# Attention scores of the first decoder layer: from zero-padded keys on 128 partitions to 32 partitions a head, four heads in one burst

## The chip, the cores and the metric

The kernel runs on one core of a Trainium2 chip. The metric is the device time of one execution in microseconds (us); lower is better. TensorE is called PE here, VectorE DVE, ScalarE ACT, GpSimdE POOL, and SyncE, which issues the DMAs, SP.

## The reference, cut to what matters

The program is a decoder of two layers on 8 sequences of 512 tokens and width 512: attention, a gelu over a context, a mixture of 64 experts, a second attention, a cross attention and a gated layer. The change is in the first attention, which has 16 heads of 32 dimensions:

```python
qkv = x @ w_attn.T + b_attn
q, k, v = jnp.split(qkv, 3, axis=2)                 # 16 heads of 32
att = jnp.einsum('bhid,bhjd->bhij', q, k) / jnp.sqrt(jnp.float32(hd))
S = jax.nn.relu(att[:, 0])                          # head 0 is the gate of all heads
...                                                 # a running sum FF of S over the rows
att = att - FF[:, None]                             # and only the ~100 smallest FF of a row are kept
y = jax.nn.softmax(att, axis=-1) @ v
```

All of it is float32. The causal mask makes row tile t (128 rows) need only its first (t+1)*128 columns.

## The kernel before

The first layer's attention (`pruned_attention_stage`) takes one sequence at a time, in two blocks, each of which ends when all engines are done with it.

The first block, `between_heads`, ends the sequence before (its "tail": output projection, norms, context, router, shared expert) and starts the next. The start projects q, k and v in twelve steps (`project` on PE, `drain_projection` on ACT, each four PE products of 512 columns). It computes the gate scores of head 0 (L248), and from them on DVE the 101 smallest values a row by repeated MAX8 and MATCH_REPLACE8 (L323, L324). A fixed string of letters sets the order of tail and start on every engine. A k projection is drained by four ACT instructions of 32 partitions (L223). Each writes one head into its own 128-partition slab of `kpad`; the other 96 partitions of a slab are zero from a memset at the start of the program (L162). So the product of q (all four heads of a group, 128 partitions) with a slab gives one head's scores.

The second block, `heads`, has 32 units for a sequence: 4 groups g of four heads, 4 row tiles t, and 2 pairs of heads p, in this order. A unit takes these steps, and every engine runs its steps in a fixed order:

- PE, scores (L381): two products of (t+1)*128 columns into banks 0 and 1, or 2 and 3 for the odd unit. They wait until DVE has read the unit two back (`scores_out`).
- DVE (L420): adds the bias and keeps the row minimum, once for each head; then the reciprocal of the row sums of the unit before (L427).
- ACT (L447): the exponential, once for each head.
- POOL (L472): multiplies both heads by the reciprocal.
- PE, three units later (LAG = 3): transposes of 128x128 (L406), head 0 into bank 4 and head 1 into bank 5. They wait for POOL and for the copies of the unit before.
- DVE (L435) and ACT (L456): copy bank 4 and bank 5 out.
- PE (L394): four products of 32 output partitions with v, once for each of the four key tiles of a finished group, between the transposes of the next group.

A product in float32 stands in the trace as two MATMUL records, each after a load of the stationary operand (LDWEIGHTS, row PEld). A transpose has one.

Of the kernel before, what the change touches and what calls it, by code (L numbers as in the profile page):

```python
# [54 lines left out]
def pruned_attention_stage(nc, A, scr, cst, trips):  # L55
# [5 lines left out]
    with ExitStack() as ctx:  # L61
# [22 lines left out]
        xT = sb("xT", [P, NC, S])  # L84
        yT = sb("yT", [P, NC, S])
        qT = sb("qT", [P, NC, S])
        kpad = sb("kpad", [P, H, S])
        v = sb("v", [P, NT, D])
        bias = sb("bias", [P, NT, S])
        probs = sb("probs", [P, 4, 2, S])  # L90
# [42 lines left out]
        with nc.Block() as block:  # L133
            @block.sync
            def _(sp):
                sp.dma_start(w_qkv[:, :, :], A["w_qkv0"].rearrange("(c p) n -> p c n", p=P)).then_inc(setup_in, 16)
                sp.dma_start(b_qkv[:, :], A["b_qkv0"]).then_inc(setup_in, 16)
                sp.dma_start(b_proj[:, :], A["b_proj0"].rearrange("(a n) -> a n", a=1).to_broadcast([P, D]))\
                    .then_inc(setup_in, 16)

                sp.wait_ge(setup_pool, 4)
                sp.dma_start(scr["slots"][1:E * CAP + 1, :].rearrange("(e n) o -> e (n o)", n=CAP),
                             work[0:E, 0:CAP]).then_inc(setup_slots, 16)
                sp.dma_start(scr["slots"][0:1, :], work[0:1, 0:1]).then_inc(setup_slots, 16)
                for j in range(NJ):
                    sp.dma_start(scr["rows"][T + j * P:T + (j + 1) * P, :], x2w[:, 0, :]).then_inc(setup_slots, 16)
                    sp.dma_start(scr["acc"][T + j * P:T + (j + 1) * P, :], x2w[:, 0, 0:D]).then_inc(setup_slots, 16)
                sp.wait_ge(setup_slots, (2 + 2 * NJ) * 16)

            @block.gpsimd  # L150
            def _(pool):
                pool.iota(tok[:, :], pattern=[[P, NT]], base=-S, channel_multiplier=1,
                          allow_small_or_imprecise_dtypes=True).then_inc(setup_pool, 1)
                pool.iota(slot1[:, :], pattern=[[CAP, E]], base=1, channel_multiplier=0,
                          allow_small_or_imprecise_dtypes=True).then_inc(setup_pool, 1)
                pool.iota(work[:, 0:CAP], pattern=[[1, CAP]], base=T, channel_multiplier=0,
                          allow_small_or_imprecise_dtypes=True).then_inc(setup_pool, 1)
                pool.memset(x2w[:, 0, :], 0.0).then_inc(setup_pool, 1)

            @block.vector  # L160
            def _(dve):
                dve.memset(kpad[:, :, :], 0.0)  # L162
                dve.memset(gelu_out[:, :], 0.0)
                dve.memset(ctx_rows[:, :], 0.0)
                dve.memset(run[:, 0, :], 0.0)
                dve.memset(idx[:, :], 4 * E * CAP)
                dve.wait_ge(setup_in, 3 * 16)

                dve.tensor_scalar(b_qkv[:, 0:NC], b_qkv[:, 0:NC], QSCALE, None, ALU.mult)
# [44 lines left out]
        def drain_projection(act, j):  # L214
            kind, i = PROJ[j]
            act.wait_ge(proj_full, j + 1)
            src = bank[j % 2]
            if kind == "q":
                last = act.activation(qT[:, i, :], src[:, :], ACT.Identity, scale=QSCALE, bias=b_qkv[:, i:i + 1])
            elif kind == "k":  # L220
                for h in range(HG):
                    r = slice(h * DH, (h + 1) * DH)
                    last = act.activation(kpad[r, i * HG + h, :], src[r, :], ACT.Identity,  # L223
                                          bias=b_qkv[r, NC + i:NC + i + 1])
            else:
                last = act.activation(v[:, i, :], src[:, :], ACT.Copy)
            last.then_inc(proj_drained, 1)
# [7 lines left out]
        def gate_pe(pe):  # L235
            pe.wait_ge(loaded, 16)
            for step in range(GATE_STEPS):
# [4 lines left out]
                if step == 1:  # L242

                    pe.wait_ge(proj_drained, 2)
                    for t in range(NT):
                        if t >= 2:
                            pe.wait_ge(gate_relu, t - 1)
                        pe.matmul(bank[2 + t % 2][:, 0:width(t)], qT[:, 0, t * P:(t + 1) * P],  # L248
                                  kpad[:, 0, 0:width(t)], start=True, stop=True).then_inc(gate_full, 1)
                if step == 3:  # L250

                    pe.wait_ge(gate_masked, 2 * NT)
# [106 lines left out]
        def heads(b, first=False):  # L359
# [3 lines left out]
            with nc.Block() as block:  # L363
# [9 lines left out]
                @block.tensor  # L373
                def _(pe):
                    for n in range(N + LAG + NT):
                        if n < N:
                            g, t, p = UNITS[n]
                            if n >= 2:
                                pe.wait_ge(scores_out, 2 * (n - 1))
                            for hh in range(2):  # L380
                                mm = pe.matmul(bank[2 * (n % 2) + hh][:, 0:width(t)], qT[:, g, t * P:(t + 1) * P],  # L381
                                               kpad[:, HG * g + 2 * p + hh, 0:width(t)], start=True, stop=True)
                            mm.then_inc(scores_full, 1)
                        m = n - LAG
                        if m >= PER_G and m % PER_G < NT:

# [1874 lines left out]
```

## Time and profile before

| | us |
|---|---|
| median of 3 runs | 5323.14 (5321.99 to 5323.77) |
| the profiled execution | 5323.47 |
| its span in the trace | 5321.7 |
| PE busy | 4279.8 (80%) |
| DVE busy | 3086.4 (58%) |
| POOL busy | 2229.8 (42%) |
| ACT busy | 2153.1 (40%) |

The span is the time from the first to the last instruction. Busy times overlap, and a share of the whole span says little of one stage: the first attention ends at 1917 us, and the change touches only that part. The clock of PE is granted by the chip at one of two levels, 1.2 or 2.4 GHz; the column PEclk of a stretch is its mean (1.00 is 2.4 GHz throughout).

### The profile page before, as it was taken

Reading aid. Unit: us, or ns where it says so; the run is one execution under the profiler, and the core shown is the slowest. Engines: PE = TensorE matmul, PEld = TensorE weight load, DVE = VectorE, ACT = ScalarE, POOL = GpSimd, SP = SyncE. Lnnn points to the kernel's source line nnn. Section 1 sums busy time; section 2 is a strip of 40 time slices with the busy share of each in tenths; the row PEclk is TensorE's granted clock in tenths of the full one; section 3 lists DMA queues with packets and bytes.
Section 4 is the critical chain, followed back from the end, with each engine's and each line's share of the span. In section 5 each row is a group of like instructions: output and inputs, shape, how many; then the busy total and the mean of one; then the engine's idle time right before and its main releaser. Section 6 shows DMA issues by size and latency. Waiting matters only on the chain. (4 is left out here: it accounts for less than half of the span.)

```text
span 5321.7 us, 64601 instructions
## 1 busy us (share of the span) xinstructions
PE 4279.8 (80%) x19937; PEld 2594.0 (49%) x19937; DVE 3086.4 (58%) x7266; ACT 2153.1 (40%) x4699; POOL 2229.8 (42%) x1929
## 2 busy tenths in 40 slices
PE   5878778787877659999998678878787787867998
PEld 2444434444444348888887344444443444433443
DVE  6465564756647336666665355455554555546775
ACT  2332414334143225555554345354452544523332
POOL 1433324343233446666665234143341524422443
PEclk8989999999999879999999899999899998988999
DMA  2000000000000048778786312122131221302110
GB/s 80 9 28 17 26 19 17 27 8 27 25 18 27 9 130 231 226 232 233 227 230 172 109 33 70 55 49 72 28 79 53 51 65 29 85 21 107 64 52 18
DMA packets 247644, 406.99 MB, mean 76 GB/s; under 512 B 49754, under 2 KB 115482, under 8 KB 247426
## 3 DMA queue, kind: packets, MB, share of 16 engines
q1 hardware_dynamic: 209538, 332.95, 20.3%
q0 software_dynamic: 37888, 71.49, 5.9%
q8 instruction: 94, 1.54, 0.1%
q14 instruction: 124, 1.02, 0.1%
HBM read 255.13 MB, written 82.07 MB: 63 GB/s over the span
## 5 line engine op out<-in xcount | busy, mean ns | idle before, releaser
L1529 POOL TENSOR_TENSOR l_probs<-l_probs,l_rsum 128x1024 f32<-128x1024 f32 x256 | 484.0, 1893 | 368.1 <-DVE l_rsum L1482 365.9
L919 PE MATMUL moe_bank<-moe_rowsT_part,moe_gu_part 128*128 128x256 f32 x4608 | 571.8, 285 | 11.6 <-DVE moe_rowsT_part L1028 7.5
L919 PEld LDWEIGHTS moe_bank<-moe_rowsT_part,moe_gu_part 128*128 128x128 f32 x4608 | 562.6, 193 | 28.5 <-issue 27.0
L381 PE MATMUL l_bank<-l_kpad,l_qT 128*128 128x128 f32 (+3 forms) x1024 | 329.2, 451 | 142.2 <-PEq L742 142.2
L472 POOL TENSOR_TENSOR l_probs<-l_probs,l_rsum 128x256 f32<-128x256 f32 (+3 forms) x256 | 318.4, 1253 | 294.6 <-DVE l_rsum L427 294.6
L1475 DVE TENSOR_REDUCE l_nmax<-l_psum 128x2 f32<-128x1024 f32 x256 | 313.1, 1223 | 179.4 <-PE l_psum L1435 176.9
L1504 ACT ACTIVATE l_probs<-l_psum,l_nmax 128x512 f32<-128x512 f32 x512 | 347.4, 685 | 165.3 <-DVE l_nmax L1475 162.9
L447 ACT ACTIVATE l_probs<-l_probs,l_nmax 128x384 f32<-128x384 f32 (+3 forms) x512 | 282.9, 554 | 296.2 <-DVE l_nmax L420 296.2
L420 DVE CUSTOM_DVE_ANT_0 l_probs<-l_bank,l_bias 128x384 f32<-128x384 f32 (+3 forms) x512 | 230.7, 488 | 220.1 <-PE l_bank L381 220.0
L1464 PE MATMUL l_psum<-cst_ident,l_probs 128*128 128x128 f32 x2048 | 296.9, 282 | 49.7 <-ACT l_pT L1514 41.6
L919 PE MATMUL moe_bank<-moe_dn_part,moe_hid_part 128*128 128x512 f32 x1152 | 281.0, 397 | 66.6 <-POOL moe_hid_part L1106 58.6
L1464 PEld LDWEIGHTS l_psum<-cst_ident,l_probs 128*128 128x128 f32 x2048 | 228.4, 143 | 211.9 <-issue 99.1
L354 POOL DMA_INDIRECT scratch_slots<-l_tok,l_idx x288 | 282.2, 980 | 109.1 <-issue 84.8
L1106 POOL TENSOR_TENSOR moe_hid_part<-moe_hid,moe_hid_part 128x256 fp32r<-128x256 f32 x192 | 317.2, 1742 | 0.0
L1028 DVE TENSOR_TENSOR moe_gu_part<-moe_w_gu,moe_gu_part 128x1536 fp32r<-128x1536 f32 x128 | 276.6, 2161 | 42.4 <-ACT moe_gu_part L992 42.0
L1093 POOL DMA_INDIRECT moe_rows<-scratch_rows,moe_gidx x128 | 160.4, 1253 | 302.5 <-DVE moe_gidx L1056 273.5
L381 PEld LDWEIGHTS l_bank<-l_kpad,l_qT 128*128 128x128 f32 x1024 | 176.1, 205 | 201.8 <-issue 179.1
L919 PEld LDWEIGHTS moe_bank<-moe_dn_part,moe_hid_part 128*128 128x128 f32 x1152 | 212.3, 189 | 122.7 <-issue 80.5
L1308 PE MATMUL l_psum<-l_xT,l_w_qkv 128*128 128x512 f32 x512 | 239.6, 604 | 23.8 <-DVE l_q_low L1328 14.1
L406 PE MATMUL l_bank<-cst_ident,l_probs 128*128 128x128 f32 x1280 | 205.7, 283 | 51.6 <-DVE l_pT L435 30.9
L1490 DVE COPY l_pT<-l_psum 128x512 f32<-128x512 f32 x256 | 175.1, 684 | 124.0 <-PE l_psum L1464 124.0
L210 PE MATMUL l_bank<-l_xT,l_w_qkv 128*128 128x512 f32 x512 | 228.5, 598 | 22.5 <-DMA l_xT<-in_xT 22.5
(264 smaller groups left out, 8663.0 us busy)
## 6 DMA issues: line engine op xcount, KB each, us to landing
moe_w_gu<-in_w_gate SPq DMA_DIRECT2D x64, 768.0 KB, 9.9
moe_w_gu<-in_w_up SPq DMA_DIRECT2D x64, 768.0 KB, 12.1
moe_w_dn<-in_w_down SPq DMA_DIRECT2D x64, 768.0 KB, 6.5
l_q_stack<-l_q_high SPq DMA_DIRECT2D x256, 64.0 KB, 2.0
l_k_stack<-l_k_high SPq DMA_DIRECT2D x256, 64.0 KB, 2.0
l_k_stack<-l_k_low SPq DMA_DIRECT2D x256, 64.0 KB, 2.0
l_q_stack<-l_q_low SPq DMA_DIRECT2D x256, 64.0 KB, 2.0
scratch_rows<-l_x2w SPq DMA_DIRECT2D x8, 1152.0 KB, 4.9
```

The lines of the kernel that those rows point to most:

```text
L354: pool.indirect_dma_start(out=scr["slots"][:, :], out_offset=bass.IndirectOffsetOnAxis(ap=idx[:, k:k + 1], axis=0), in_=tok[:, k // TOPK:k ...
L381: mm = pe.matmul(bank[2 * (n % 2) + hh][:, 0:width(t)], qT[:, g, t * P:(t + 1) * P], kpad[:, HG * g + 2 * p + hh, 0:width(t)], start=True, ...
L447: act.activation(pr, pr, ACT.Exp, scale=-1.0, bias=nmax[:, n % 4, hh:hh + 1], accum_out=psums[:, n % 4, hh:hh + 1]).then_inc(exp_done, 1)
L472: pool.tensor_tensor(pr, pr, rsum[:, n % 4, :].rearrange("p (h a) -> p h a", a=1) .to_broadcast([P, 2, width(t)]), ALU.mult).then_inc(prob ...
L919: mm = pe.matmul(out, left(a).bitcast(F32R), right(b).bitcast(F32R), start=(first and k == 0), stop=(last and k == len(TERMS) - 1))
L1028: return dve.tensor_tensor(rest.bitcast(F32R), whole, high, ALU.subtract)
L1106: pool.tensor_tensor(hid_parts[s][1][:, f, :].bitcast(F32R), hid[s][:, f, :], hid_parts[s][0][:, f, :], ALU.subtract).then_inc(hid_low, 1)
L1308: mm = pe.matmul(bank[proj_bank(j)], w_qkv[:, c, at:at + P], xT[:, c, :], start=(c == 0), stop=(c == NC - 1))
L1464: mm = pe.transpose(bank[4 + hh][:, kc * P:(kc + 1) * P], probs[:, m % DEEP, hh, kc * P:(kc + 1) * P], ident[:, :])
L1475: dve.tensor_reduce(nmax[:, n % DEEP, :], psum[:, 2 * (n % 2):2 * (n % 2) + 2, :], AX.X, ALU.max, negate=True).then_inc(max_ready, 1)
L1504: act.activation(probs[:, n % DEEP, hh, :], bank[2 * (n % 2) + hh], ACT.Exp, bias=nmax[:, n % DEEP, hh:hh + 1], accum_out=psums[:, n % DEE ...
L1529: pool.tensor_tensor(pr, pr, rsum[:, n % DEEP, :].rearrange("p (h a) -> p h a", a=1) .to_broadcast([P, 2, S]), ALU.mult).then_inc(probs_re ...
```

## The change

The slabs `kpad` become one array `kT` of the shape of `qT`, in which head h of a group lies on partitions 32h to 32h+31. A k projection is drained by one ACT instruction of 128 partitions. The products of scores read 32 partitions of q and k, and the four heads of a group stand on four different groups of 32 partitions. The order on PE changes too: an even step issues the scores of its own unit and of the next one, four heads into four banks, and an odd step issues none. The memset is gone.

```diff
-        kpad = sb("kpad", [P, H, S])
+        kT = sb("kT", [P, NC, S])
...
-                dve.memset(kpad[:, :, :], 0.0)
...
             elif kind == "k":
-                for h in range(HG):
-                    r = slice(h * DH, (h + 1) * DH)
-                    last = act.activation(kpad[r, i * HG + h, :], src[r, :], ACT.Identity,
-                                          bias=b_qkv[r, NC + i:NC + i + 1])
+                last = act.activation(kT[:, i, :], src[:, :], ACT.Identity, bias=b_qkv[:, NC + i:NC + i + 1])
...
-                        pe.matmul(bank[2 + t % 2][:, 0:width(t)], qT[:, 0, t * P:(t + 1) * P],
-                                  kpad[:, 0, 0:width(t)], start=True, stop=True).then_inc(gate_full, 1)
+                        pe.matmul(bank[2 + t % 2][:, 0:width(t)], qT[0:DH, 0, t * P:(t + 1) * P],
+                                  kT[0:DH, 0, 0:width(t)], start=True, stop=True).then_inc(gate_full, 1)
...
-                        if n < N:
-                            g, t, p = UNITS[n]
-                            if n >= 2:
-                                pe.wait_ge(scores_out, 2 * (n - 1))
-                            for hh in range(2):
-                                mm = pe.matmul(bank[2 * (n % 2) + hh][:, 0:width(t)], qT[:, g, t * P:(t + 1) * P],
-                                               kpad[:, HG * g + 2 * p + hh, 0:width(t)], start=True, stop=True)
-                            mm.then_inc(scores_full, 1)
+                        if n < N and n % 2 == 0:
+                            for nn in (n, n + 1):
+                                g, t, p = UNITS[nn]
+                                if nn >= 2:
+                                    pe.wait_ge(scores_out, 2 * (nn - 1))
+                                for hh in range(2):
+                                    r = slice((2 * p + hh) * DH, (2 * p + hh + 1) * DH)
+                                    mm = pe.matmul(bank[2 * (nn % 2) + hh][:, 0:width(t)], qT[r, g, t * P:(t + 1) * P],
+                                                   kT[r, g, 0:width(t)], start=True, stop=True)
+                                mm.then_inc(scores_full, 1)
```

In PE's program inside `heads`, at the row tile t = 3 of a group, the kernel before has the two units' scores apart, with transposes between them. Banks 0 to 3 take scores, banks 4 and 5 transposes; the brackets name the semaphores that an instruction waits for.

```order
L381 MATMUL l0_bank0<-l0_kpad,l0_qT 128x512 [waits l0_scores_out]
L381 MATMUL l0_bank1<-l0_kpad,l0_qT 128x512
L394 MATMUL l0_bank6<-l0_pT,l0_v 32x128 x4
L406 MATMUL l0_bank4<-cst_ident,l0_probs 128x128 [waits l0_pT_out_dve,l0_probs_ready]
L406 MATMUL l0_bank4<-cst_ident,l0_probs 128x128
L406 MATMUL l0_bank5<-cst_ident,l0_probs 128x128 [waits l0_pT_out_act]
L406 MATMUL l0_bank5<-cst_ident,l0_probs 128x128
L381 MATMUL l0_bank2<-l0_kpad,l0_qT 128x512 [waits l0_scores_out]
L381 MATMUL l0_bank3<-l0_kpad,l0_qT 128x512
```

In the changed kernel the same place of the first group, where no product with v stands yet, reads so (L379 is the line of the scores now, L404 that of the transposes):

```order
L379 MATMUL l0_bank0<-l0_kT,l0_qT 128x512 [waits l0_scores_out]
L379 MATMUL l0_bank1<-l0_kT,l0_qT 128x512
L379 MATMUL l0_bank2<-l0_kT,l0_qT 128x512 [waits l0_scores_out]
L379 MATMUL l0_bank3<-l0_kT,l0_qT 128x512
L404 MATMUL l0_bank4<-cst_ident,l0_probs 128x128 [waits l0_pT_out_dve,l0_probs_ready]
L404 MATMUL l0_bank4<-cst_ident,l0_probs 128x128
L404 MATMUL l0_bank5<-cst_ident,l0_probs 128x128 [waits l0_pT_out_act]
L404 MATMUL l0_bank5<-cst_ident,l0_probs 128x128
```

The scores of the second unit have moved ahead of the transposes of the unit three back, which now stand behind both waits on `scores_out`. DVE, ACT and POOL keep their order inside `heads`.

## Rows read from the trace of the kernel before

**Rows 1.** The costliest groups: line, engine, shapes, count | busy us, mean ns | idle before.

```profile
L381 PE MATMUL l_bank<-l_kpad,l_qT 128*128 128x128 f32 (+3 forms) x1024 | 329.2, 451 | 142.2 <-PEq L742 142.2
```

**Rows 2.** Stretches: one group, one whole heads block, part of the next sequence's.

```profile
143.97:162.81 18.84, 17.02 (x106) 9.87 (x105) 11.33 (x49) 12.72 (x41) 9.94 (x8) 1.00 0.00 1
...
405.00:425.00 20.00, 15.18 (x109) 7.83 (x107) 8.43 (x28) 9.66 (x25) 12.64 (x9) 1.00 0.00 1
111.90:192.00 80.10, 71.82 (x416) 43.28 (x416) 45.19 (x192) 51.21 (x164) 44.72 (x36) 0.95 0.06 18
```

**Rows 3.** PE in order of time: start, duration (us), count, idle before.

```profile
151.62 1.06 PE L394 MATMUL l_bank<-l_pT,l_v 128*32 128x512 f32 x8 [0.44 <-issue]
152.61 0.44 PE L406 MATMUL l_bank<-cst_ident,l_probs 128*128 128x128 f32 x2
...
154.27 0.85 PE L394 MATMUL l_bank<-l_pT,l_v 128*32 128x384 f32 x8
...
156.72 0.64 PE L394 MATMUL l_bank<-l_pT,l_v 128*32 128x256 f32 x8
...
157.78 1.88 PE L381 MATMUL l_bank<-l_kpad,l_qT 128*128 128x512 f32 x4
159.59 0.43 PE L394 MATMUL l_bank<-l_pT,l_v 128*32 128x128 f32 x8
...
160.44 1.88 PE L381 MATMUL l_bank<-l_kpad,l_qT 128*128 128x512 f32 x4
162.16 0.82 PE L406 MATMUL l_bank<-cst_ident,l_probs 128*128 128x128 f32 x6
```

**Rows 4.** Groups by shape in 143.97 to 162.81 us; columns as in rows 1.

```profile
L472 POOL TENSOR_TENSOR l_probs<-l_probs,l_rsum 128x1024 f32<-128x1024 f32 x2 | 3.7, 1892 | 1.2 <-DVE l_rsum L427 1.2
L420 DVE CUSTOM_DVE_ANT_0 l_probs<-l_bank,l_bias 128x512 f32<-128x512 f32 x5 | 3.3, 690 | 3.3 <-PE l_bank L381 3.3
...
L447 ACT ACTIVATE l_probs<-l_probs,l_nmax 128x512 f32<-128x512 f32 x4 | 2.9, 714 | 2.3 <-DVE l_nmax L420 2.3
L447 ACT ACTIVATE l_probs<-l_probs,l_nmax 128x384 f32<-128x384 f32 x4 | 2.4, 608 | 2.6 <-DVE l_nmax L420 2.6
...
L420 DVE CUSTOM_DVE_ANT_0 l_probs<-l_bank,l_bias 128x384 f32<-128x384 f32 x4 | 2.1, 555 | 2.2 <-PE l_bank L381 2.2
...
L447 ACT ACTIVATE l_probs<-l_probs,l_nmax 128x256 f32<-128x256 f32 x4 | 2.0, 500 | 0.9 <-DVE l_nmax L420 0.9
...
L420 DVE CUSTOM_DVE_ANT_0 l_probs<-l_bank,l_bias 128x256 f32<-128x256 f32 x4 | 1.5, 422 | 1.1 <-PE l_bank L381 1.1
...
L456 ACT ACTIVATE l_pT<-l_bank 128x512 f32<-128x512 f32 x2 | 1.2, 586 | 0.0
...
L456 ACT ACTIVATE l_pT<-l_bank 128x256 f32<-128x256 f32 x2 | 0.7, 360 | 0.0
...
L456 ACT ACTIVATE l_pT<-l_bank 128x128 f32<-128x128 f32 x2 | 0.5, 267 | 0.3 <-PE l_bank L406 0.3
```

**Rows 5.** PE's weight loads in order of time, columns as in rows 3.

```profile
151.58 0.19 PEld L394 LDWEIGHTS l_bank<-l_pT,l_v 128*32 128x32 f32 x8 [0.81 <-DVE l_pT L435]
...
162.71 0.53 PEld L381 LDWEIGHTS l_bank<-l_kpad,l_qT 128*128 128x128 f32 x4
```

**Rows 6.** ACT, PE and DVE around the first k projection of the second sequence.

```profile
220.92 2.75 ACT L223 ACTIVATE l_kpad<-l_bank,l_b_qkv 32x512 f32<-32x512 f32 x4 [2.75 <-PE l_bank L210]
...
223.72 2.64 PE L248 MATMUL l_bank<-l_kpad,l_qT 128*128 128x128 f32 x8 [2.84 <-ACT l_kpad L223]
...
224.25 0.86 DVE L311 TENSOR_SCALAR l_probs<-l_bank 128x128 f32<-128x128 f32 x2 [35.93 <-PE l_bank L248]
```

**Rows 7.** The start of the program: DVE's memset, and what SP waited for.

```profile
4.32 6.88 DVE L162 MEMSET l_kpad<- 128x8192 f32 x1 [4.32 <-issue]
...
SPq L133 <- DMA scratch_acc<-l_x2w: 9.9, 1, 9.9
```

## The prediction

> **What bounds the kernel now.** The list of the costliest groups comes first: the score products of `heads` are PE's dearest group in the first attention, 1024 records and 329.2 us busy [rows 1]. Whether PE sets the pace there is read from the busy times of stretches. One steady group of four heads (8 units, from the scores of its first unit to those of the next group's first) takes 18.84 us; PE is busy 17.02 of them, ACT 12.72, DVE 11.33, POOL 9.94, at full clock [rows 2]. So PE is the bound of `heads`, ACT the next one, with some 6 us of room a group. A whole `heads` block is 80.1 us [rows 2], and there are 8.
>
> PE's order of time shows why. The four records of a unit at t = 3 take 1.88 us from the first start to the last end, and the next instruction starts 1.81 or 1.72 us after the first [rows 3]: about 0.43 us a record of 512 columns. This goes linearly with columns, 0.107 us for 128, so the 32 records of a group cost 2 x 4 x (0.107 + 0.213 + 0.32 + 0.427) = 8.5 us. The products with v are another matter: eight records of 512 columns take 1.06 us altogether, and the transposes follow 0.99 us after their start [rows 3]. One after the other they would take 3.4 us. These eight write four different groups of 32 output partitions, so four run side by side, and the pair of records that one float32 product needs does not hinder this. Their eight weight loads take 0.19 us together [rows 5].
>
> **The change, part by part.**
>
> *Scores.* No row of before shows products that share the array by input partitions. The nearest are those with v, which share it by output partitions. I take their durations for the four heads of a pair of units: 0.43, 0.64, 0.85 and 1.06 us at t = 0, 1, 2, 3 [rows 3]. PE then spends about 0.35 + 0.57 + 0.78 + 0.99 = 2.7 us a group on scores in place of 8.5. The bounds are full overlap and none (8.5 us again). I choose the first, since the only sharing that the trace shows is complete.
>
> PE alone would then need some 13 us a group (18.84 - 5.8), which is about ACT's 12.7. Neither can be reached, since the engines wait for each other in fixed orders. So I follow a round from one burst of scores to the next. Nothing of it waits longer at t = 3 than this chain: the burst (1.06), DVE's first head (0.69), ACT's two exponentials (2 x 0.714), ACT's copy of the unit three back, queued behind them (256 columns, 0.36), the transposes of head 1 that wait for this bank (three, 0.33 by the six in 0.82), and then the next burst [rows 3, 4]. With four handovers at an estimated 0.05 us it is 4.1 us. At t = 2: 0.85 + 0.56 + 1.22 + 0.27 + 0.22 + 0.2 = 3.3. At t = 1: 0.64 + 0.42 + 1.00 + 0.59 + 0.22, and here the product with v of 512 columns stands between copy and transposes (0.99), with handovers 4.1. At t = 0 the chain runs through POOL, whose multiplications of the widest units take 1.89 us each [rows 4]. The transposes wait for the first unit of the pair before: from its burst 1.06 + 0.69 + 1.43, 0.9 until DVE has done the second unit and comes to the reciprocal, 1.89, eight transposes (0.88) and handovers (0.4), 7.3 in all for the rounds t = 3 and t = 0, so 3.2 for t = 0. The sum is 14.7; where copies of one unit queue behind another's exponentials I expect another 0.1 or 0.2 a round, and take 15.3 a group.
>
> A full group thus saves 18.84 - 15.3 = 3.5 us. The first has no products with v, starts with PE cold and is short of work, and I give it 1.5 (estimate: half). A block saves 1.5 + 3 x 3.5 = 12.0 us, eight of them 96 us. The end of a block (transposes and copies only) stays.
>
> *The order.* The transposes of unit n-3 stand behind the second unit's wait on `scores_out`. That is DVE's reading of unit n-1. In DVE's order it is ahead of the copy that the transposes' bank waits for anyway. So this costs nothing while DVE is in step; otherwise up to DVE's two heads (1.3 us) twice a group, which the upper end takes in.
>
> *Change of shape.* The array goes over from products with v to transposes in 0.99 us where 2 x 0.427 = 0.85 are streamed [rows 3]: 0.14 us. The change brings two such switches around each burst, 8 a group, 1.1 us of PE. They are hidden by the idle time that PE now has; the one on the chain is in the handovers. The Trainium skill ("TensorEngine Tiling (Array Packing)", Key Properties) says that changing the tiling mode drains the engine; by that rule the price would be of the same kind.
>
> *The k drains.* In `between_heads` PE and DVE wait for the four ACT instructions of the first k (2.75 us); DVE has by then been idle 35.93 us, and its selection starts from there [rows 6]. One instruction of 0.69 us (a DVE or ACT pass over 512 columns here) replaces them: 2.06 us earlier, in each of 8 blocks, 16.5 us. DVE, which carries the selection to the block's end, starts earlier by as much. If something else (the scatters on POOL's queue) held the end, it would be nothing. The other three k drains of a sequence fall while DVE selects and PE has other work: nothing. The gate products themselves stay as long: 512 columns are streamed either way.
>
> *The memset.* 6.88 us of DVE at the start, but SP waited 9.9 us there for the DMAs of the setup, longer than DVE worked [rows 7]: nothing.
>
> Sum, against the profiled execution of 5323.5 us (0.3 above the median): 5323.5 - 96 - 16.5 = 5211 us.
>
> **The rivals.**
>
> *The loads come one after another.* A load of 128 columns starts every 0.11 to 0.13 us (four in 0.53), where the 32-column ones shared the time [rows 5]. If the eight of a burst queue, the last starts 0.77 us in, and the burst takes 1.05, 1.15, 1.26 and 1.37 us: 1.8 more a group. It is 17.1 us then, and a block saves about 6: 5323.5 - 8 x (6 + 2.06) = 5259 us. For it: the stationary operand is as wide as before. Against it: different partitions feed different loads. The Trainium skill ("TensorE: Matmul & The Clock Gate", LDWEIGHTS) says that a load's time goes by its columns, whatever the rows; by that rule each of the eight stays as long, and whether they overlap decides. The same page (Part 3) gives 3.07 times for four tiles of 32 rows and 512 columns; by it a burst would take 8 x 0.427 / 3.07 = 1.1 us, as I have it.
>
> *No overlap, and slower.* If products on different input partitions run in turn, PE has its 8.5 us of scores again. It also has eight switches of 0.14 more a group, which nothing hides when PE is the bound, and transposes that wait behind four heads. That is 1.1 a group or more: 8 x (4.4 - 2.06) = 19 us slower, 5342 us. It decides once the block loses more than the 2.06 us that the drain brings, that is with practically no overlap. Against it stand the products with v.
>
> *The clock falls, and slower.* PE has fewer busy columns, and the clock could go to 1.2 GHz inside `heads`. Then a group has 2 x 2.7 (scores), 2 x 4.4 (40 transposes of 0.11), 2 x 2.7 (products with v) and waits of 1.5: 21.1 us, 2.3 more than now, 8 x (9 - 2) = 56 us, 5380 us. Against it: between 405 and 425 us PE was busy 15.18 of 20 us, at clock 1.00 throughout [rows 2]. I expect PE busy about 75% in `heads`, the same.
>
> *ACT is reached.* If the waits shrink to what ACT itself needs, a group is about 13.3 us: 5.5 x 4 = 22 a block, 8 x 24 = 192, 5131 us.
>
> *The change does less.* If the order's cost appears or the k drain is hidden, 5230 to 5245 us; this is part of the forecast's own range.
>
> **How the numbers follow.** The forecast (5180 to 5245 us) gets 0.66, loads in turn 0.14, no overlap 0.08 (half of it within 0.2%), the falling clock 0.06, ACT reached 0.06. The predicted time is 5211 us. The range takes the forecast and the loads: 5168 to 5263 us. Faster by over 0.2% (10.6 us, about what a measurement of this kernel can tell from no change): 0.66 + 0.14 + 0.06 = 0.86, within 0.2% 0.04, slower 0.10.
>
> **What would show it.** In the changed profile a burst at t = 3 should take about 1.06 us for 8 records, its starts four at a time 0.43 us apart, and its loads together. A group should take 15.3 us, with ACT busy over 80% of it and PE about 75% at clock 1.00. DVE's idle time before the gate (L311) should be 33.9 us, and the first DMA after the setup should not move. Wrong would be: records of a burst that start 0.43 us apart one by one, loads in a row, a PEclk under 0.9 in `heads`, or a block end that POOL holds.

## The result and the profile after

The changed kernel takes 5270.45 us (median of 4 runs, 5267.08 to 5279.46) against 5323.23 us before (4 runs): ratio 0.9904 [0.9887, 0.9921], about 52 us faster (52.8 by the medians). The prediction was 5211 us, range 5168 to 5263. The sign was right, and less than half of the gain came.

The profiled executions: 5323.47 us before, 5267.63 us after, spans 5321.7 and 5265.9 us. The 55.8 us between the spans split so. A `heads` block is counted from PE's first scores (L379, L381 before) to the last output copy on ACT (L461 after).

| part of the span | before, us | after, us | difference | forecast |
|---|---|---|---|---|
| start to the first `heads` | 111.9 | 108.1 | -3.8 | -2.1 |
| 8 `heads` blocks | 632.6 | 556.8 | -75.8 | -96 |
| 7 blocks between them | 1031.6 | 1059.1 | +27.5 | -14.4 |
| the rest | 3545.6 | 3541.9 | -3.7 | 0 |

So 20 us are missing in `heads`, and 42 us between the blocks, where the only term was the k drain.

First the page, busy time by engine and the group of the scores [rows 1]:

```profile
PE 4217.1 (80%) x19937; PEld 2518.1 (48%) x19937; DVE 3072.1 (58%) x7265; ACT 2081.5 (40%) x4603; POOL 2232.6 (42%) x1929
...
L379 PE MATMUL l_bank<-l_kT,l_qT 32*128 32x128 f32 (+3 forms) x1024 | 134.9, 570 | 145.4 <-PEq L740 140.7
```

The scores keep PE busy for 134.9 us where it was 329.2 [rows 1]. Next the stretches: a steady group, and a `heads` block, as in [rows 2] (busy time and records of PE, PEld, DVE, ACT, POOL; then the granted clock):

```profile
137.32:152.86 15.54, 12.37 (x105) 6.06 (x104) 11.07 (x49) 12.40 (x43) 9.94 (x8) 1.00 0.01 2
108.13:177.00 68.87, 56.38 (x416) 29.21 (x416) 44.54 (x192) 49.48 (x163) 44.64 (x36) 0.87 0.06 21
```

The group takes 15.54 us in place of 18.84, at full clock. Over the block the clock is 0.87 where it was 0.95 for this first block of before [rows 2]. PE in that group, in order of time, to lay beside [rows 3]:

```profile
144.82 0.44 PE L404 MATMUL l_bank<-cst_ident,l_probs 128*128 128x128 f32 x2
145.18 0.93 PE L379 MATMUL l_bank<-l_kT,l_qT 32*128 32x384 f32 x8
146.04 0.85 PE L392 MATMUL l_bank<-l_pT,l_v 128*32 128x384 f32 x8
...
148.64 1.14 PE L379 MATMUL l_bank<-l_kT,l_qT 32*128 32x512 f32 x8
149.71 0.43 PE L392 MATMUL l_bank<-l_pT,l_v 128*32 128x128 f32 x8
150.06 0.66 PE L404 MATMUL l_bank<-cst_ident,l_probs 128*128 128x128 f32 x4
151.67 0.52 PE L404 MATMUL l_bank<-cst_ident,l_probs 128*128 128x128 f32 x3 [0.95 <-DVE l_pT L433]
152.38 0.55 PE L404 MATMUL l_bank<-cst_ident,l_probs 128*128 128x128 f32 x3 [0.20 <-ACT l_pT L454]
```

Eight score records of 512 columns take 1.14 us together; four of them, half the heads, took 1.88 us in [rows 3]. In this group DVE waited 7.3 us for scores before the change and 2.6 after it; PE waited 1.4 us for the copies (L435, L456) before and 2.9 after (L433, L454). The loads of the burst, to lay beside [rows 5]:

```profile
148.63 0.31 PEld L379 LDWEIGHTS l_bank<-l_kT,l_qT 32*128 32x128 f32 x8 [0.17 <-DVE l_nmax L418]
```

Eight loads in 0.31 us. The k drain and the gate of the second sequence, ACT, then PE, then DVE, answer to [rows 6]:

```profile
206.15 0.69 ACT L220 ACTIVATE l_kT<-l_bank,l_b_qkv 128x512 f32<-128x512 f32 x1 [2.75 <-PE l_bank L209]
```

```profile
206.89 2.63 PE L244 MATMUL l_bank<-l_kT,l_qT 32*128 32x128 f32 x8 [0.78 <-ACT l_kT L220]
```

```profile
207.41 0.86 DVE L307 TENSOR_SCALAR l_probs<-l_bank 128x128 f32<-128x128 f32 x2 [33.25 <-PE l_bank L244]
```

PE waits 0.78 us for the drain where it was 2.84. At the start of the program SP waits as long as in [rows 7], and its first DMA behind the setup issues at 17.27 us (17.26 before):

```profile
SPq L133 <- DMA scratch_acc<-l_x2w: 9.9, 1, 9.9
```

Where the time was lost shows in PE's rows of one steady block between two `heads`. Before, then after:

```profile
655.66 15.79 PE L516 MATMUL l_bank<-l_w_proj,l_yT 128*128 128x512 f32 x32 [6.74 <-PEq L774]
...
683.65 7.03 PE L206 MATMUL l_bank<-l_w_qkv,l_xT 128*128 128x512 f32 x16
...
735.05 3.29 PE L525 MATMUL l_bank<-cst_ident,l_x2w 128*128 128x128 f32 x16 [7.00 <-DVE l_x2w L622]
739.05 3.79 PE L541 MATMUL l_bank<-l_w_router,l_pT 128*128 128x64 f32 x32 [0.70 <-ACT l_pT L575]
742.67 13.95 PE L557 MATMUL l_bank<-l_pT,l_w_sgu 128*128 128x512 f32 x32
```

```profile
617.77 17.00 PE L514 MATMUL l_bank<-l_w_proj,l_yT 128*128 128x512 f32 x32 [6.60 <-PEq L772]
...
642.41 3.23 PE L244 MATMUL l_bank<-l_kT,l_qT 32*128 32x128 f32 x8 [0.78 <-ACT l_kT L220]
645.57 9.88 PE L205 MATMUL l_bank<-l_w_qkv,l_xT 128*128 128x512 f32 x16
...
699.79 3.68 PE L523 MATMUL l_bank<-cst_ident,l_x2w 128*128 128x128 f32 x16 [6.97 <-DVE l_x2w L620]
704.16 7.09 PE L539 MATMUL l_bank<-l_w_router,l_pT 128*128 128x64 f32 x32 [0.69 <-ACT l_pT L573]
711.04 16.42 PE L555 MATMUL l_bank<-l_pT,l_w_sgu 128*128 128x512 f32 x32
```

The same instructions, with the same shapes and the same waits, take 3.79 and 7.09 us (router), 13.95 and 16.42 us (shared expert), 7.03 and 9.88 us (v projection). The longer ones ran partly or wholly at 1.2 GHz: in this block of after the granted clock was 0.50 over the router's 6.88 us, 0.85 over those of the shared expert and 0.71 over those of v; in that of before all three stood at 1.00. Two stretches show a whole block of before and one of after.

```profile
874.29:1021.39 147.10, 111.57 (x316) 54.03 (x316) 92.02 (x258) 25.86 (x43) 37.91 (x51) 0.92 0.07 23
```

```profile
1054.98:1210.70 155.72, 122.40 (x316) 59.85 (x317) 92.14 (x258) 18.00 (x31) 37.41 (x51) 0.85 0.06 21
```

PE has 316 records in both. DVE's work is the same (92.0 and 92.1 us), ACT's is less by the drains. PE is busy 10.8 us longer, at clock 0.85 in place of 0.92.

By stage, from the starts of PE's rows (us; 1.2 GHz is how long the granted clock was at that level in the block):

| block | output proj. | q0, k0 | gate | v | transposes | router | shared expert | whole | 1.2 GHz |
|---|---|---|---|---|---|---|---|---|---|
| before, 6 of 7 | 15.6 | 9.87 | 2.48 | 6.87 | 4.00 | 3.62 | 13.79 | 146.4 | 24.2 |
| before, first | 15.65 | 9.87 | 2.48 | 6.87 | 4.36 | 6.88 | 16.29 | 152.8 | 40.7 |
| after, first | 15.43 | 7.81 | 2.56 | 6.97 | 4.36 | 3.62 | 13.79 | 144.9 | 26.5 |
| after, 3 of 7 | 15.5 | 7.81 | 2.56 | 6.97 | 4.36 | 6.88 | 15.5 | 149.6 | 34.6 |
| after, 3 of 7 | 16.8 | 7.81 | 3.18 | 9.70 | 4.36 | 6.88 | 16.2 | 155.0 | 47.6 |

One of the last three had 51.0 us at 1.2 GHz. The other stages agree to 0.2 us, but for the first block after, where the shared expert's last products (L562) took 1.5 us longer; the next `heads` did not start later for it. Against before less the drain, the seven blocks lost 42 us: router 16, shared expert 10, v 9, output projection 3, gate and transposes 2 each.

### The profile page after: what moved, and what is told of

It reads as the page before. It is cut to its first block and busy times, and to the rows that moved or that the text cites. A ratio compares the mean times of both kernels' runs of the same rounds, so it can differ in the third digit from the quotient of the medians.

```text
span 5265.9 us, 64504 instructions
## 1 busy us (share of the span) xinstructions
PE 4217.1 (80%) x19937; PEld 2518.1 (48%) x19937; DVE 3072.1 (58%) x7265; ACT 2081.5 (40%) x4603; POOL 2232.6 (42%) x1929
## 5 line engine op out<-in xcount | busy, mean ns | idle before, releaser
L917 PE MATMUL moe_bank<-moe_dn_part,moe_hid_part 128*128 128x512 f32 x1152 | 282.1, 398 | 68.6 <-POOL moe_hid_part L1104 60.3
L404 PE MATMUL l_bank<-cst_ident,l_probs 128*128 128x128 f32 x1280 | 250.3, 322 | 59.4 <-DVE l_pT L433 36.6
L1306 PE MATMUL l_psum<-l_xT,l_w_qkv 128*128 128x512 f32 x512 | 237.7, 600 | 23.9 <-DVE l_q_low L1326 14.2
L379 PE MATMUL l_bank<-l_kT,l_qT 32*128 32x128 f32 (+3 forms) x1024 | 134.9, 570 | 145.4 <-PEq L740 140.7
L404 PEld LDWEIGHTS l_bank<-cst_ident,l_probs 128*128 128x128 f32 x1280 | 155.4, 158 | 199.2 <-issue 104.7
```

Of the source, the lines that this page charges most:

```text
L404: mm = pe.transpose(bank[4 + hh][:, kc * P:(kc + 1) * P], probs[:, m % 4, hh, kc * P:(kc + 1) * P], ident[:, :])
L917: mm = pe.matmul(out, left(a).bitcast(F32R), right(b).bitcast(F32R), start=(first and k == 0), stop=(last and k == len(TERMS) - 1))
L1306: mm = pe.matmul(bank[proj_bank(j)], w_qkv[:, c, at:at + P], xT[:, c, :], start=(c == 0), stop=(c == NC - 1))
```

## The experiments

Ratios are to the kernel before on the same chip, with a 95% interval.

### The two halves of the change apart

The drains alone put back (k drained by four instructions into `kT`):

```diff
-                last = act.activation(kT[:, i, :], src[:, :], ACT.Identity, bias=b_qkv[:, NC + i:NC + i + 1])
+                for h in range(HG):
+                    r = slice(h * DH, (h + 1) * DH)
+                    last = act.activation(kT[r, i, :], src[r, :], ACT.Identity, bias=b_qkv[r, NC + i:NC + i + 1])
```

> The changed kernel with the k projections drained by four ACT instructions of 32 partitions again. Theory (the granted clock decides what is lost between the heads blocks, by where PE's pauses fall in time): the gate starts 2.06 us later in each of 8 sequences, 16.5 us of plain work more; if the clock's stretches at half fall as after the change, the time is 5270 + 16 = 5286 us, but they may move, and the time between two heads blocks then differs from 151.9 to 157 us by whole steps of 3 to 6 us, with the difference in the router and shared expert rows (L539, L555) alone. Rival (the 42 us that are missing are a fixed price of the new drain or the 32-partition products in the block between): taking the drain back gives at least 2.06 us a sequence more and otherwise nothing, 5286 us, with the router's rows as after the change.

Measured: 5302.41 us, 0.9958 [0.9944, 0.9972]. The stage q0, k0 is 9.88 us in all seven blocks, 7.81 without the edit, so the drain is worth 2.06 us a block as forecast. But all seven blocks are at the slow pattern (155.7 us: v 9.7, router 6.88, shared expert 16.2), so the edit costs 34.5 us of span where the drain accounts for 16.5. Both the theory and the rival put 5286 us; what speaks for the theory is that v is now slow in all seven blocks and not in three, and the router in all seven and not in six. `heads` stays at 69.5 us.

The new order of PE alone, on the padded keys with 128 partitions:

```diff
-                        if n < N:
-                            g, t, p = UNITS[n]
+                        if n < N and n % 2 == 0:
+                            for nn in (n, n + 1):
+                                g, t, p = UNITS[nn]
```

> The kernel before (zero padding, 128 partitions, four drains) with the new order alone: four heads of two units issued together. Theory: nothing overlaps, a burst of 512 columns takes 8 x 0.43 = 3.4 us, and the transposes stand behind it: heads 79 to 82 us, the time 5325 to 5350 us, apart from shifts of the clock. Rival (the order makes the gain): heads under 75 us.

Measured: 5388.26 us, 1.0113 [1.0094, 1.0133]. A `heads` block takes 80.3 us where it was 78.8: the order by itself costs 1.5 us on padded keys and gains nothing. More important is what follows it. The program between the `heads` blocks is that of before, yet six of seven of these blocks take 155.2 us, not 146.4. Its transposes and router:

```profile
1217.77 3.67 PE L526 MATMUL l_bank<-cst_ident,l_x2w 128*128 128x128 f32 x16 [7.03 <-DVE l_x2w L623]
1222.12 7.09 PE L542 MATMUL l_bank<-l_w_router,l_pT 128*128 128x64 f32 x32 [0.69 <-ACT l_pT L576]
```

The router is at 7.09 us although no product of this attention reads 32 partitions. So the loss between the blocks is not bound to the new shape. This loss is also why the time lies above the 5325 to 5350 us expected; all four runs took 5385 to 5390 us.

The shape alone, in the old order (32 partitions, one pair of heads a unit):

```diff
-                        if n < N and n % 2 == 0:
-                            for nn in (n, n + 1):
+                        if n < N:
+                            for nn in (n,):
```

> The changed kernel with the old order: each step issues the two heads of its own unit, on 32 partitions each. The two still can overlap. Theory (the gain in heads comes from overlap of products on different partitions): a unit of 512 columns takes about 1.06 us for its four records, PE spends 2 x 2.7 us a group on scores with twice as many changes of shape, and heads takes 69 to 73 us against 69.5 when paired and 78.8 before. Rival (the order matters, the overlap does not): heads stays near 79 us.

Measured: 5428.64 us, 1.0193 [1.0142, 1.0243], slower than both. Twenty us of its first `heads` block, and the first 93.7 of the 104.3 us of that block:

```profile
140.00:160.00 20.00, 20.00 (x86) 10.38 (x84) 9.92 (x41) 11.35 (x35) 8.55 (x7) 0.50 0.00 0
...
108.30:202.00 93.70, 92.53 (x364) 43.53 (x365) 44.14 (x188) 49.44 (x159) 36.92 (x31) 0.50 0.05 15
```

PE is busy for 92.53 of these 93.70 us and stands at 1.2 GHz throughout. The kernel before has these records in this order with 128 partitions, and runs at clock 1.00 [rows 2]. The first five `heads` blocks take 92.1 to 104.3 us, with 68.8 to 102.9 us of them at 1.2 GHz; the last three take 73.6 us, with 20.7. At full clock a steady group of this kernel takes 16.4 us (25.9 at 1.2 GHz), against 18.84 with padded keys in the same order and 15.54 in the changed kernel. So at full clock the shape brings 2.4 of the 3.3 us a group, and the order the other 0.9, on 32 partitions only. One pair of heads does overlap: its four records of 512 columns take 2.08 us at half clock, where one head's two records would take 1.7 us (2 x 0.427, doubled) and two heads in turn 3.4.

```profile
142.11 2.08 PE L379 MATMUL l_bank<-l_kT,l_qT 32*128 32x512 f32 x4
```

### Is it the time at which the blocks fall?

A pause between the blocks, 1, 2 or 4 DVE instructions of 1.76 us in the block that clears the semaphores:

```diff
+                    for h in range(pause):
+                        dve.memset(pT[:, h, :, :], 0.0)
```

One, after and before:

> The changed kernel with one added memset of 2048 columns on DVE (about 1.75 us) between two blocks, 7 times, with all engines waiting: 12 us of pure delay. Theory (clock by timing): the time does not follow the delay; the router rows (3.6 us at full clock, 6.9 at half) change level in some sequences, so the sum comes out anywhere from 5245 to 5300 us, and the time between heads blocks by trip changes by other than 1.75 us. Rival (fixed price): 5270 + 12 = 5282 us, each trip 1.75 us longer.

> The kernel before with the one memset of 1.75 us added, 7 times. In the kernel before six of seven trips repeat to 0.1 us with the router at full clock. Theory (clock by timing): that repeat is broken; trips get longer by more than 1.75 us where the router falls to half clock (up to 1.75 + 5.7), 5323 + 12 to 5323 + 52 us. Rival (the 42 us have nothing to do with timing): 5335 us, the router at full clock as before.

Measured: 5275.98 us, 0.9915 [0.9898, 0.9931], and 5323.67 us, 0.9999 [0.9989, 1.0009]. The memset fits into time in which the engines wait anyway. No block moved by more than 0.1 us, so neither run says anything on the theories.

Two, after:

> The same with two memsets (about 3.5 us, 7 times, 24.5 us of pure delay). Theory (clock by timing): again not 24.5 us more; if the router falls into full clock in all sequences as in the kernel before, a trip saves 5.7 us of what it lost and the time is about 5270 + 25 - 40 = 5255 us. Rival: 5295 us, each trip 3.5 us longer.

Measured: 5268.61 us, 0.9903 [0.9887, 0.992], with neither the theory's 5255 us nor the rival's 5295. The pause shows as 0.06 to 0.2 us, and still the profiled execution has another pattern: 155.0, 155.2, then 144.7 and 150.4 in turn (144.9, 149.8, then 155.0 and 149.6 after). In those of 144.7 us router and v are at full clock. The seven blocks take 14.2 us less than after; `heads`, whose blocks alternate between 69.4 and 72.5 us, takes 3.9 more, and the start and the part behind the last `heads` 4.2 and 4.3 more. But the pause did not do this: the first of the seven blocks runs ahead of the first memset, and it is already at 155.0 us, where it is 144.9 after. The program is the same up to there. What differs is that this execution reached its first `heads` at 112.3 us and the other at 108.1. So two executions of the same instructions stand at different levels.

Four, before and after:

> The kernel before with four memsets (7 us of DVE) between two blocks, 7 times. One such memset was hidden whole and two nearly whole in what the other engines need there, so some 3.4 us a trip should come through, 24 us. Theory (clock by timing): the trips do not repeat at 146.4 + 3.4 between heads blocks; router and shared expert fall to half clock in some or all of them, 5.7 us a trip more: 5347 to 5390 us. Rival (the block between has its clock by what it does, not by when): 5347 us, router at 3.62 us.

> The changed kernel with the same four memsets. Theory (clock by timing): 24 us of delay come through, and the router's and shared expert's level changes by trip; between 5255 (all trips with the fast router) and 5310 us. Rival (by content): 5294 us, with the router slow in six of seven trips as in the changed kernel.

Measured: 5383.31 us, 1.0079 [1.0059, 1.0099], and 5281.55 us, 0.9902 [0.9882, 0.9922]. The pause is now 3.8 us a block. In the kernel before, 146.4 should have become 150.2 us. It became 156.4, in six of seven blocks:

```profile
1222.45 3.68 PE L525 MATMUL l_bank<-cst_ident,l_x2w 128*128 128x128 f32 x16 [7.06 <-DVE l_x2w L622]
1226.81 7.09 PE L541 MATMUL l_bank<-l_w_router,l_pT 128*128 128x64 f32 x32 [0.69 <-ACT l_pT L575]
```

Nothing of the change is in this kernel. With the pause, router and shared expert stand at the lower clock, at some 6 us a block; the time falls in the range of the theory, and all four runs (5373 to 5388 us) lie above the rival's 5347. The kernel before moved on this chip too: twelve executions took 5312.01 to 5346.43 us, median 5336.64, at mean clocks of 0.937 to 0.930. So the ratio shows less than the two traces; yet this median with seven times 3.8 us is 5363, and all four runs with the pause lie above that.

In the changed kernel the pause acts from the second block on. The first is as it was, 145.0 us, and the second now has its router at full clock (7.09 us after):

```profile
484.06 3.79 PE L539 MATMUL l_bank<-l_w_router,l_pT 128*128 128x64 f32 x32 [0.69 <-ACT l_pT L573]
```

Four of its seven routers came to full clock, 3.62 us from start to start, so the profiled execution is only 3.5 us longer, with seven pauses of 3.8 us in it; the median is 11 us above that of after, on another chip.

### Is it PE's pause ahead of them?

Ahead of the transposes PE waits 7 us for DVE (L620, L622 before). Seven products that nobody reads were put there:

```diff
+                if step == 13:
+                    keep_warm(pe, bank[2], 7)
...
+            for _ in range(n):
+                pe.matmul(out[:, :], w_qkv[:, 0, 0:P], w_qkv[:, 0, 0:512], start=True, stop=True)
```

> The kernel before with only the seven unread products ahead of the transposes of the second norm, where PE is idle for 7 us; nothing else added. In the kernel before the router (3.62 us) and the shared expert (13.79 us) are at full clock in six of seven trips already. Theory (what a pause does to the clock depends on when it falls; the added products remove this pause): the transposes are at full clock too, 1.2 us less a trip, and the first trip loses its slow router: 5323 - 8 - 9 = 5306 us, if the heads blocks keep their clock. Rival (no effect of the pause on the clock): 5323 us.

> The changed kernel with the same seven products. Theory (most of the missing gain is the router and the shared expert at half clock): transposes 1.55, router 3.26, shared expert 1.8 to 2.4 us less in each slow trip, about 7 us in six of seven trips: 5270 - 42 = 5228 us, and 75 to 85 us below the kernel before with the same products. Where the projection of v is slow too (9.7 in place of 7.0) it may stay so. Rival (the missing gain is another wait): within 10 us of 5270.

Measured: before 5319.79 us, 0.9966 [0.9956, 0.9977]; after 5240.53 us, 0.9822 [0.9804, 0.984]. In the changed kernel:

```profile
902.65 6.17 PE L727 MATMUL l_bank<-l_w_qkv 128*128 128x512 f32 x14
...
909.88 2.03 PE L525 MATMUL l_bank<-cst_ident,l_x2w 128*128 128x128 f32 x16 [1.06 <-DVE l_x2w L622]
912.70 3.79 PE L541 MATMUL l_bank<-l_w_router,l_pT 128*128 128x64 f32 x32 [0.79 <-ACT l_pT L575]
916.32 13.95 PE L557 MATMUL l_bank<-l_pT,l_w_sgu 128*128 128x512 f32 x32
```

The transposes take 2.03 us (3.68), the router 3.79 (7.09), the shared expert 13.95 (16.42). The seven blocks sum to 1016.8 us where they were 1059.1, that is 42.3 us less; the rival of another wait (within 10 us of 5270) is out. Two blocks of seven still have 4.8 us of router, one has v at 9.69, and `heads` lost 5.3 us. The kernel before gains less: its seven blocks fall by 10.8 us to 1020.8, since only its transposes and one router had been slow, and its `heads` blocks rise from 78.9 to 80.1 us, with 7.7 us at 1.2 GHz in place of 3.1. The 5306 us expected had them unchanged. With the pause filled in both, the change is worth 0.9822 / 0.9966 = 0.986, some 77 us. The seven blocks are then 4.0 us shorter than those of before, where the drain alone should make it 14.4: about 10 of the 42 us stay lost.

Fillers also at the end of `between_heads` (11 products) and in the block that clears the semaphores (3), beside the seven:

> The kernel before with products whose results nobody reads, put where PE waits: 3 in the block of semaphore clears, 7 ahead of the transposes of the second norm (where PE is idle 7 us), 11 at the end of the block between the heads blocks (where it is idle 15.4 us). Theory (the clock falls after these pauses): PEclk stays at 1.00 in nearly the whole first attention; the output projection takes 13.7 us in place of 15.6 to 15.8, the first units of heads are not cold. DVE is the bound of most of the rest, so I expect 1 to 4 us a trip less: 5295 to 5320 us. Rival (the clock follows something else): no change of the clock, the time as before or longer.

> The changed kernel with the same added products. Theory: the half-clock stretches between the blocks vanish, so a trip is heads 69.5 less 1 for the warm start plus a block between of 146.4 - 2.06 - 1 to 3 = 141.5 to 143.5 us; seven trips of 151.9 on average come down by 8 to 10 us, to about 5195 to 5215 us, and the distance to the kernel before with the same products is 9.5 + 2.06 a sequence, 90 us. Rival (the new products or their order cost 6 us a trip otherwise): the distance to the kernel before with the same products stays at 53 us.

Measured: 5300.96 us, 0.9949 [0.9931, 0.9967], and 5231.83 us, 0.9818 [0.9793, 0.9844]. They are level with the seven alone for the changed kernel (0.9822). The distance between the two is 69 us, between the theory's 90 and the rival's 53. In before, `heads` runs without any 1.2 GHz from the second block on (77.7 us, 78.8). In the changed kernel it doesn't: its blocks take 68.6 to 73.2 us with 13.7 to 30.5 us at half clock. The two do not enter `heads` alike, though: PE stood idle for 0.3 to 1.5 us between the last added product and the first scores in before, and for 3.3 to 5.0 us in the changed kernel. So this pair does not part the shape from the pause. And the products in the clearing block made the next one start later: the stage from the end of `heads` to the output projection went from 5.9 to 9.2 to 9.5 us in five of seven. Of the gains over the plain kernels, 24.8 and 14.8 us lie behind the last `heads`; why was not followed up.

### Do the gate's 32 partitions prolong it?

In three blocks the changed kernel has the gate at 3.18 and v at 9.70 us. On padded keys, in the new order, the gate was as slow (3.86 us in six of seven blocks) and v behind it was at 6.87. The gate products were given 128 partitions again, from a key slab padded with zeros, and all else left:

```diff
+                if i == 0:
+                    act.activation(kgate[0:DH, :], src[0:DH, :], ACT.Identity,
+                                   bias=b_qkv[0:DH, NC:NC + 1]).then_inc(kgate_ready, 1)
...
-                        pe.matmul(bank[2 + t % 2][:, 0:width(t)], qT[0:DH, 0, t * P:(t + 1) * P],
-                                  kT[0:DH, 0, 0:width(t)], start=True, stop=True).then_inc(gate_full, 1)
+                        pe.matmul(bank[2 + t % 2][:, 0:width(t)], qT[:, 0, t * P:(t + 1) * P],
+                                  kgate[:, 0:width(t)], start=True, stop=True).then_inc(gate_full, 1)
```

The second kernel has this and the seven products.

> The changed kernel, but the gate scores of head 0 (eight records a sequence) use all 128 partitions again, from one zero-padded array that one ACT instruction of 32 partitions fills first; the gate starts as early as in the changed kernel. Theory A (the 32-partition gate products prolong the half clock into the projection of v): the projection of v takes 6.9 us in every trip, where it took 9.7 in three of seven, 3 us less in three or four trips; router and shared expert may stay slow: 5260 us. Theory B (only the time at which PE pauses decides): v is slow as often as before or at other trips, and the time is 5270 us within the change of the pattern.

> The same with the seven unread products in PE's 7 us pause ahead of the second norm's transposes. Theory A: v at 6.9, router at 3.6, a block between of 142 to 144 us in every trip, 5225 us, the fastest kernel of the study. Theory B: as the changed kernel with the seven products, 5240 us.

Measured: 5266.59 us, 0.9867 [0.9852, 0.9882], and 5229.94 us, 0.9798 [0.9784, 0.9811]. A block with the slow output projection, of the first kernel:

```profile
618.55 16.95 PE L521 MATMUL l_bank<-l_w_proj,l_yT 128*128 128x512 f32 x32 [6.68 <-DVEq L779]
635.34 7.03 PE L212 MATMUL l_bank<-l_xT,l_w_qkv 128*128 128x512 f32 x16
643.23 2.61 PE L251 MATMUL l_bank<-l_kgate,l_qT 128*128 128x128 f32 x8 [0.86 <-ACT l_kgate L224]
645.68 7.03 PE L208 MATMUL l_bank<-l_w_qkv,l_xT 128*128 128x512 f32 x16
```

The output projection is as slow as it was (16.95 and 17.00 us), and v behind it is at 7.03, not 9.88. Blocks of 155.0 us became 151.6, those of 149.6 stayed. So the 32-partition gate products hold the low clock into v: 3.4 us in three of seven blocks, 10 us in all. The time, 5266.59 us, lies between the two expected; v at 6.87 us from start to start in all seven blocks of both kernels decides for theory A. The second kernel has the lowest ratio of the study, 2.0% below the kernel before, but its interval overlaps those of the other two filled kernels. Its seven blocks sum to 1017.0 us, no less than with the seven products alone, and three routers are still at 4.4 to 4.7 us, where 3.6 was expected in all.

## Why the prediction was wrong

**Right: the bursts overlap.** The forecast for t = 1 and 2 held within 0.08 us (0.71, 0.93 for 0.64, 0.85), for t = 3 it was 1.06 and is 1.14, for t = 0 0.43 and 0.50. Eight records in turn would take 8 x 0.427 = 3.4 us, so the burst is 3.0 times as fast. The Trainium skill ("TensorE: Matmul & The Clock Gate", Part 3) measured 3.07 times for four tiles of 32 rows and 512 columns, and the trace agrees. The loads overlap too (eight in 0.31 us), which drops the rival "in turn"; "no overlap" falls with it.

**Right: the steady group.** 15.3 us forecast, 15.54 measured; ACT 12.40 of 15.54 us (80%), PE 12.37 (80%, 75% forecast), clock 1.00. The rounds took 4.22, 3.46, 4.25 and 3.61 us (burst to burst, in the prediction's order t = 3, 2, 1, 0), for 4.1, 3.3, 4.1 and 3.2, so the sum through ACT's and DVE's queues held step by step, to 0.4 us.

**Right: the k drain and the memset.** The drain brought 2.06 us in every block, shown both ways by the run with four drains. The memset is worth nothing. DVE's idle time before the gate fell from 35.93 to 33.25 us (33.9 forecast). The order "costs nothing while DVE is in step" was nearly right: 1.5 us a block on padded keys.

**Wrong: the term "1.5 + 3 x 3.5 = 12.0 us a block, eight of them 96".** It was 75.8, 9.3 a steady block. From the starts of the groups' scores, before and after: first group 13.3 and 13.23, second 18.1 and 15.97, third 18.85 and 15.54, fourth and end 28.6 and 24.8. The later groups save 9.3 of the forecast 10.5. Where they stood at full clock, as in the first block of the run with two memsets, the second took 15.0 us and the fourth with the end 24.3; that saves 10.7, so the sum for them was right and the clock took the rest. The first group saves nothing. It runs at 1.2 GHz now for 10.4 us or all of its length: a block has 17 to 20 us at that level, 3.1 before. The prediction named a PEclk under 0.9 in `heads` as a sign of being wrong, and the first block had 0.87. Bursts there, the first and that of t = 3:

```profile
108.13 0.81 PE L379 MATMUL l_bank<-l_kT,l_qT 32*128 32x128 f32 x8 [34.01 <-PEq L740]
...
116.18 2.09 PE L379 MATMUL l_bank<-l_kT,l_qT 32*128 32x512 f32 x8
```

They are 0.50 and 1.14 us at full clock. This is the step "starts with PE cold": I had the cold start as it was in before, where it ends after 3 us. The shape does it, not the order: with the new order on padded keys `heads` has 3.7 us at 1.2 GHz, and with the old order on 32 partitions 20.7 to 102.9 us, in the worst of them with PE busy nearly throughout. Over all kernels of the study no `heads` block on padded keys has more than 8.6 us at 1.2 GHz, and none on 32 partitions less than 10.2. How much of the first group's missing 1.5 us is the clock's stays open, since no first group on 32 partitions ran at full clock. The 80.1 us of the prediction are the first block of before, where the others take 78.9; its sum does not use them.

**Wrong: the block between the `heads` was held fixed but for the drain.** This is the larger miss, 42 us. The rival on the clock was placed inside `heads` alone; the stretch that spoke against it [rows 2] was at 1.00, and a steady group stayed so. The place to ask was the row with a 7 us wait ahead of the router. The first block of before already had it at 6.88 us, and the next six at 3.62, with the same program:

```profile
282.18 7.09 PE L541 MATMUL l_bank<-l_w_router,l_pT 128*128 128x64 f32 x32 [0.69 <-ACT l_pT L575]
```

That was the warning, and it stood in the trace: 146.4 us was one of at least two levels of this block. Two kernels with before's program between the blocks stand at the other, 155.2 and 156.4 us. One had a new order in `heads`, the other a pause of 3.8 us. So the good level of before was not the block's own: changes elsewhere lost it. That the same holds for the changed kernel is shown by the four memsets there, which moved the level of the router with its program unchanged, and by the first block of the run with two, which differs from that of after with nothing changed at all. Of the 42 us, 10 are the gate products' own; the other 32 were lost against a level that before had in six blocks of seven by luck, not by what is in them.

The Trainium skill ("TensorE: Matmul & The Clock Gate", Why this matters for your kernels) advises against idle gaps between bursts of products, since the clock falls back in them. The trace agrees: with the 7 us pause filled, the 16 transposes behind it took 2.03 us in place of 3.68.

**Open.** What makes the last three blocks of the unpaired kernel rise to full clock after 17 us while the first five take 69 to 103. What decides the level of a block: the runs show that it moves with edits elsewhere and from one execution to the next, each pattern is read from one profiled execution a kernel, and a pause both moves the blocks behind it and lengthens PE's idle time, which no run here parts. The 1.7 us ahead of the first `heads` beyond the drain are less than executions with the same program up to there differ by (107.7 to 112.3 us with `kT`, 109.8 to 112.9 with `kpad` in the old order). The same holds for the 3.7 us behind the last `heads` (3541.8 to 3546.2 us with none, one or two memsets). The kernel with the padded gate had 7 us more in that last part, which is why its median shows less than its blocks.

## What to carry to other kernels

Before a change is priced in one stage, look whether PE's stages elsewhere run at one level of the clock in every repetition: a repeated block that takes 152.8 us once and 146.4 six times may be on an edge, and a change elsewhere can move it and lose there part of what it brings. Fill or remove the pause first, then measure: the same change was worth 52 us with the pause and about 77 us without it, on another chip. Products on 32 partitions are cheap when four heads go together at full clock; where they were the first behind a pause here, the clock came back later.

## What the runs showed of the hardware

The granted clock does not follow PE's busy time: 20.00 of 20 us busy at 0.50 with records of 32 partitions, the same order on 128 partitions at 1.00. Nor does the shape alone fix it: later blocks with the same records rose to 1.00 after 17 us. Four heads on four groups of 32 partitions run side by side though each float32 product is two records: 1.14 us for eight of 512 columns, their loads 0.31 us. At 1.2 GHz the same burst took 2.09 us, and a pair of heads alone 2.08: the second pair added nothing. A single row can tell the level of a stage: 32 router records of 64 columns took 3.79 us at one and 7.09 at the other.
